# Softmax sums over pairs of steps, the output bias added in DRAM, and other projection weights

## What was changed

The value tiles no longer carry 64 columns of ones beside each head's values. VectorE adds the exponentials of two steps into a PAIR tile, and TensorE multiplies these pair tiles with ones, four steps at a time, in rounds that lie some rounds behind the context. One unit's sums are so copied with the next unit's context. The reciprocal is taken for two units at once, on 128 partitions. PT has 12 buffers where it had 8. SyncE copies the residual from DRAM to DRAM in 32 pieces, GpSimd issues 32 DMAs that add the bias to them there, each after the one before it has landed, and GpSimd's own additions are gone. The projection matmuls of a tile are spread over its rounds by other weights, and VectorE's divisions are placed by a running estimate of its backlog. The rest of the kernel is as before.

```diff
-        def V128(t):
-            return bfv((32 + 2 * t) * KB, 1024)
+        def VAL(t):
+            return bfv((32 + t) * KB, 512)
+
+        def PAIR(m):
+            return bfv((48 + 2 * (m % 8)) * KB, 1024)
...
+        PT_KB = (146, 148, 150, 152, 154, 156, 158, 160, 182, 184, 186, 188)
+
         def PT(n):
-            return bfv((146 + 2 * (n % 8)) * KB, 1024)
+            return bfv(PT_KB[n % 12] * KB, 1024)
...
-        def sum_steps(k):
-            return [m for n in ctx_steps(k) if n % 4 == 3 for m in range(n - 3, n + 1)]
+        def sum_group(k):
+            u, r = divmod(k - 7, 4)
+            if 0 <= u < 63 and r < 2:
+                return 2 * u + r
+            return None
+
+        def pairs_of(k):
+            return [m // 2 for m in ctx_steps(k) if m % 2 == 1]
 
 
         FILL_AT = {}
         for i_, ks in share.items():
-            left = 16
-            w8 = [{1: 3.4, 3: 3.4}.get(len(ctx_steps(k)), 2.4 if sum_steps(k) else 4.4)
-                  for k in ks]
+            w8 = [5.4 - len(ctx_steps(k)) - (sum_group(k) is not None) for k in ks]
             for j_, k in enumerate(ks):
-                c_ = round(left * w8[j_] / sum(w8[j_:]))
-                FILL_AT[k] = (i_, 16 - left, 16 - left + c_)
-                left -= c_
-
+                FILL_AT[k] = (i_, round(16 * sum(w8[:j_]) / sum(w8)),
+                              round(16 * sum(w8[:j_ + 1]) / sum(w8)))
+
+        COPY_AT = {8 + 7 * j_ // 2: j_ for j_ in range(32)}
...
-        DIV_AT, todo = {}, []
+        DIV_AT, todo, behind = {}, [], 0.0
         for k in range(258):
-            todo += [(m // 8, part) for m in sum_steps(k) if m % 8 == 7 for part in range(2)]
-            if todo and k not in last_of_tile:
-                DIV_AT[k] = todo.pop(0)
+            copied = [m // 8 for m in ctx_steps(k) if m % 8 == 7]
+            behind += 0.7 * len(copied) + 0.75 * len(pairs_of(k))
+            behind += (0.8 if k < 140 else 1.4) * (k in last_of_tile)
+            DIV_AT[k] = []
+            while todo and (behind < 1.3 or len(todo) > 5):
+                DIV_AT[k].append(todo.pop(0))
+                behind += {"sum": 0.45, "rec": 1.8, "mul": 0.9}[DIV_AT[k][-1][0]]
+            behind = max(0.0, behind - 1.9)
+            for u in copied:
+                if u:
+                    todo.append(("sum", u - 1))
+                if u and u % 2 == 0:
+                    todo += [("rec", u // 2 - 1), ("mul", u - 2), ("mul", u - 1)]
...
-                if n == 0:
-                    e.wait_ge(g_ones, 1)
                 e.wait_ge(a_exp, n + 1)
                 if st == 0 and u:
                     e.wait_ge(v_ctu, u)
@@ -610,22 +628,29 @@
                         for hh in range(2):
                             c = hh * 512 + k2 * 256
                             r = 64 * d + 32 * hh
-                            v = (2 * j2 + hh) * P + 32 * d
-                            e.matmul(CT_BANK[r:r + 32, 0:256],
-                                     V128(2 * st + k2)[:, v:v + 32],
+                            v = (2 * j2 + hh) * 64 + 32 * d
+                            m = e.matmul(CT_BANK[r:r + 32, 0:256],
+                                     VAL(2 * st + k2)[:, v:v + 32],
                                      PT(n)[:, c:c + 256], start=(st == 0 and k2 == 0),
                                      stop=(st == 7 and k2 == 1), skip_group_check=True)
-
-            def softmax_sums(n):
-                u, st = divmod(n, 8)
-                for k2 in range(2):
-                    for hh in range(2):
-                        c = hh * 512 + k2 * 256
-                        r = 64 * k2 + 32 * hh
-                        m = e.matmul(CT_BANK[r:r + 32, 256:512],
-                                     V128(2 * st + k2)[:, 64:96], PT(n)[:, c:c + 256],
-                                     start=False, stop=(st == 7), skip_group_check=True)
-                m.then_inc(p_ctx, 1)
+                if st == 7:
+                    m.then_inc(p_ctx, 1)
+
+            def softmax_sums(g):
+                if g == 0:
+                    e.wait_ge(g_ones, 1)
+                e.wait_ge(v_pair, 2 * g + 2)
+                for i in range(2):
+                    for k2 in range(2):
+                        for hh in range(2):
+                            c = hh * 512 + k2 * 256
+                            r = 64 * k2 + 32 * hh
+                            m = e.matmul(CT_BANK[r:r + 32, 256:512], onesb[:],
+                                         PAIR(2 * g + i)[:, c:c + 256],
+                                         start=(g == 126 and i == 0),
+                                         stop=(g % 2 == 1 and i == 1),
+                                         skip_group_check=True)
+                m.then_inc(p_sum, 1)
 
             def fill_bank_free(f):
                 if f == 0:
@@ -655,8 +680,8 @@
                         scores(n)
                 for n in ctx_steps(k):
                     context(n)
-                for n in sum_steps(k):
-                    softmax_sums(n)
+                if sum_group(k) is not None:
+                    softmax_sums(sum_group(k))
                 if k in FILL_AT:
...
+            e.wait_ge(v_ctu, 64)
+            softmax_sums(126)
+            softmax_sums(127)
...
+                if n >= 12:
+                    e.wait_ge(v_pair, (n - 12) // 2 + 1)
...
-                    V128(ORDER[g]).rearrange("p (k n) -> p k n", k=8)[:, :, 0:64],
-                    half(PS_A, g).rearrange("p (k n) -> p k n", k=8),
-                    bvbb.rearrange("p (k n) -> p k n", k=8)).then_inc(v_val, 1)
+                    VAL(ORDER[g]), half(PS_A, g), bvbb[:]).then_inc(v_val, 1)
...
             def copy_context(u):
-                e.wait_ge(p_ctx, 8 * u + 8)
+                if u < 64:
+                    e.wait_ge(p_ctx, u + 1)
+                e.wait_ge(p_sum, 2 * u)
                 if u >= 4:
                     e.wait_ge(v_nm, 2 * (u - 4) + 2)
                 e.tensor_copy(CTU(u), CT_BANK).then_inc(v_ctu, 1)
 
-            def divide(u, part):
-                qh, pj, qq = units[u]
-                if part == 0:
-                    e.wait_ge(v_ctu, u + 1)
-                    if u >= 2:
-                        e.wait_ge(v_nm, 2 * (u - 2) + 2)
-                    e.tensor_tensor(REC(u)[0:64, 0:256], CTU(u)[0:64, 256:512],
-                                    CTU(u)[64:128, 256:512], ALU.add).then_inc(v_sum, 1)
-                    e.wait_ge(v_sum, u + 1)
-                    e.reciprocal(REC(u)[0:64, 256:512],
-                                 REC(u)[0:64, 0:256]).then_inc(v_rec, 1)
-                    return
-                e.wait_ge(v_rec, u + 1)
-                for r in (0, 64):
-                    e.tensor_mul(CTXT(qh, pj)[r:r + 64, qq * 256:qq * 256 + 256],
-                                 CTU(u)[r:r + 64, 0:256],
-                                 REC(u)[0:64, 256:512]).then_inc(v_nm, 1)
+            def add_pair(m):
+                e.wait_ge(a_exp, 2 * m + 2)
+                if m >= 8:
+                    e.wait_ge(p_sum, (m - 8) // 2 + 1)
+                e.tensor_tensor(PAIR(m), PT(2 * m), PT(2 * m + 1), ALU.add).then_inc(v_pair, 1)
+
+            def divide(what, i):
+                if what == "sum":
+                    r = 64 * (i % 2)
+                    e.wait_ge(v_ctu, i + 2)
+                    if i >= 4:
+                        e.wait_ge(v_nm, 4 * (i // 2 - 2) + 4)
+                    e.tensor_tensor(REC(i // 2)[r:r + 64, 0:256], CTU(i + 1)[0:64, 256:512],
+                                    CTU(i + 1)[64:128, 256:512], ALU.add).then_inc(v_sum, 1)
+                    e.wait_ge(v_sum, i + 1)
+                elif what == "rec":
+                    e.wait_ge(v_sum, 2 * i + 2)
+                    e.reciprocal(REC(i)[:, 256:512], REC(i)[:, 0:256]).then_inc(v_rec, 1)
+                else:
+                    qh, pj, qq = units[i]
+                    s = 64 * (i % 2)
+                    e.wait_ge(v_rec, i // 2 + 1)
+                    for n, r in enumerate((0, 64)):
+                        e.tensor_mul(CTXT(qh, pj)[r:r + 64, qq * 256:qq * 256 + 256],
+                                     CTU(i)[r:r + 64, 0:256],
+                                     REC(i // 2)[s:s + 64, 256:512]).then_inc(v_nm, 1)
+                        e.wait_ge(v_nm, 2 * i + n + 1)
 
             def join_projection(w):
                 n, tm = divmod(w, 4)
                 e.wait_ge(p_w, w + 1)
-                e.wait_ge(g_bo, w + 1)
+                e.wait_ge(q_xc[tm], 16 * (n + 1))
                 e.tensor_tensor(XC(w), FILL_BANK, XC(w), ALU.add).then_inc(v_w, 1)
                 e.wait_ge(v_w, w + 1)
                 e.bn_stats(bns[tm][:, n * 6:(n + 1) * 6], XC(w)).then_inc(v_wst, 1)
 
             for k in range(258):
-                for m in sum_steps(k):
+                for m in ctx_steps(k):
                     if m % 8 == 7:
                         copy_context(m // 8)
```

(80 more changed lines are left out.)

## The computation

```python
def _L0_attn_ref(x, Wq, bq, Wk, bk, Wv, bv, Wo, bo):
    ...
    q = (x @ Wq + bq).reshape(B, S, NUM_HEADS, HEAD_DIM).transpose(0, 2, 1, 3)
    k = (x @ Wk + bk).reshape(B, S, NUM_KV_HEADS, HEAD_DIM).transpose(0, 2, 1, 3)
    v = (x @ Wv + bv).reshape(B, S, NUM_KV_HEADS, HEAD_DIM).transpose(0, 2, 1, 3)
    k = jnp.repeat(k, g, axis=1)
    v = jnp.repeat(v, g, axis=1)
    scores = jnp.einsum('bhqd,bhkd->bhqk', q, k) / np.sqrt(HEAD_DIM)
    attn = jax.nn.softmax(scores, axis=-1)
    ctx = jnp.einsum('bhqk,bhkd->bhqd', attn, v)
    ctx = ctx.transpose(0, 2, 1, 3).reshape(B, S, D_MODEL)
    return ctx @ Wo + bo
def _L0_ffn_ref(...):
    g = jnp.einsum('bsh,ih->bsi', hidden_state, Wg)
    u = jnp.einsum('bsh,ih->bsi', hidden_state, Wu)
    h = jax.nn.silu(g) * u
    return jnp.einsum('bsi,hi->bsh', h, Wd)
...
x = x + _L0_attn_ref(_layernorm(x, axis=-1), ...)
x = x + _L0_ffn_ref(_layernorm(x, axis=-1), ...)
```

## Baseline

| | |
|---|---|
| median of 3 runs | 1947.68 us (1941.13 to 1948.61) |
| profiled execution | 1939.09 us |
| its span, slowest core | 1937.3 us |
| whole span, busy | TensorE 1874.5 us (97%), VectorE 1194.9 us (62%), ScalarE 1096.5 us (57%), GpSimd 279.5 us (14%) |
| of 40.00 us from 420 us on, inside the attention loop | TensorE 39.15, VectorE 23.31, ScalarE 38.15, GpSimd 9.79 us; granted TensorE clock 1.00; DMA share 0.55 |
| of 40.00 us from 540 us on, in its second half | TensorE 39.80, VectorE 22.66, ScalarE 38.50, GpSimd 8.98 us; granted TensorE clock 1.00 |

### Its profile

How to read it: one execution, slowest core, us unless ns; L and a number is a source line. 1 busy time by engine, 2 the same in 40 slices (tenths; PEclk the granted TensorE clock), 3 DMA queues, 4 the chain that set the end, 5 groups by cost and what they waited for, 6 DMA issues and landing times.

```text
span 1937.3 us, 47493 instructions; the slowest of 8 cores (1920.4 to 1937.3 us)
## 1 busy us (share of the span) xinstructions
PE 1874.5 (97%) x17760; PEld 925.9 (48%) x17760; DVE 1194.9 (62%) x1913; ACT 1096.5 (57%) x1243; POOL 279.5 (14%) x459
## 2 busy tenths in 40 slices
PE   5998999999999999999999999999999989999997
PEld 3544555555555554444444444444444434444443
DVE  5723554556556667666666666666666656678667
ACT  2326998999999935444444444444444443525350
POOL 2011333323023300000000000000000000001012
PEclk9999999999999999999999999999999999999999
DMA  9644556664136676888888777777778687678967
GB/s 232 210 71 56 95 87 95 109 103 65 45 64 109 125 207 163 152 151 153 153 153 154 131 132 130 130 133 131 131 131 130 186 267 225 191 230 249 283 213 226
DMA packets 109997, 290.77 MB, mean 150 GB/s; under 512 B 14032, under 2 KB 42704, under 8 KB 96592
## 3 DMA queue, kind: packets, MB, share of 16 engines
q0 software_dynamic: 48864, 148.92, 45.7%
q1 hardware_dynamic: 60912, 138.81, 22.2%
HBM read 394.64 MB, written 60.82 MB: 235 GB/s over the span
## 4 chain that ended last, share of the span: by engine, by line
PE 89%; DMA 4%; DVE 3%; issue 2%; ACT 1%; SPq 1%; DVEq 0%; ACTq 0%; POOLq 0%
PE PS_C L753 14%; PE PS_B L753 14%; PE PS_A L753 11%; PE PS_D L614 7%; PE PS_D L556 5%; PE PS_B L846 5%; PE PS_C L846 5%; PE PS_D L846 4%; PE PS_A L846 4%; PE PS_D L645 3%; PE PS_B L547 3%; PE PS_D L625 3%; PE PS_A L534 3%; PE PS_C L594 2%; PE PS_A L594 2%
## 5 line engine op out<-in xcount | busy, mean ns | idle before, releaser
L753 PE MATMUL PS_B<-arena 128*128 128x512 bf16 x1280 | 302.4, 379 | 0.3 <-DVE arena L1225 0.3
L753 PE MATMUL PS_C<-arena 128*128 128x512 bf16 x1280 | 292.1, 379 | 0.0
L1001 ACT ACTIVATE arena<-arena 128x1024 bf16<-128x1024 bf16 x160 | 161.6, 1052 | 205.6 <-PE PS_C L846 77.6
L927 ACT ACTIVATE arena<-arena 128x1024 bf16<-128x1024 bf16 x256 | 255.1, 1047 | 0.0
L753 PE MATMUL PS_A<-arena 128*128 128x512 bf16 x1024 | 231.6, 379 | 0.7 <-DVE arena L1303 0.7
L1182 DVE TENSOR_TENSOR arena<-arena 128x1024 bf16<-128x1024 bf16 x320 | 215.3, 682 | 0.0
L753 PEld LDWEIGHTS PS_B<-arena 128*128 128x128 bf16 x1280 | 125.2, 98 | 151.3 <-issue 0.5
L753 PEld LDWEIGHTS PS_C<-arena 128*128 128x128 bf16 x1280 | 125.2, 98 | 151.0
L913 ACT ACTIVATE arena<-PS_A 128x1024 bf16<-128x1024 f32 x171 | 175.0, 1024 | 16.6 <-PE PS_A L594 15.6
L1250 DVE TENSOR_TENSOR arena<-arena 128x1024 bf16<-128x1024 bf16 x160 | 109.2, 689 | 117.9 <-ACT arena L1001 69.1
L913 ACT ACTIVATE arena<-PS_B 128x1024 bf16<-128x1024 f32 x171 | 175.1, 1024 | 9.5 <-PE PS_B L594 8.3
(11 more groups left out here) (136 smaller groups left out, 2387.4 us busy)
## 6 DMA issues: line engine op xcount, KB each, us to landing
arena<-dws SPq DMA_DIRECT2D x288, 256.0 KB, 4.9
arena<-gwt POOLq DMA_DIRECT2D x32, 1024.0 KB, 9.3
arena<-uwt POOLq DMA_DIRECT2D x32, 1024.0 KB, 9.3
dws<-dwt POOLq DMA_DIRECT2D x64, 512.0 KB, 11.5
arena<-xt SPq DMA_DIRECT2D x16, 1024.0 KB, 13.3
arena<-wq POOLq DMA_DIRECT2D x128, 128.0 KB, 4.3
arena<-wo POOLq DMA_DIRECT2D x96, 128.0 KB, 3.8
arena<-xt SPq DMA_DIRECT2D x32, 256.0 KB, 4.7
```

Source lines behind the costliest of these rows:

```text
L753: m = e.matmul(BK(bank), w[:, c * P:(c + 1) * P], factor_x(j, c), start=(first and c == 0), stop=(c == 7), skip_group_check=not first)
L927: e.activation(v, v, AF.Copy, bias=-128.0, scale=1.0).then_inc(a_cen, 1)
L1001: e.activation(dst, RG(ring_of(g, qt)), AF.Copy, bias=c, scale=1.0).then_inc(a_dcen, 1)
```

## Timing with the edit

Slower: a run takes 4.4% more time than it did.

The changed kernel takes 2036.79 us at the median (2023.44 to 2142.47 in 4 runs), the kernel before 1947.72 us. The ratio is 1.0443, with a 95% interval of 1.0379 to 1.0507: slower by over 4%. The run of 2142.47 us is disturbed (one half of the cores ran at a lower clock) and stands outside the ratio.

What follows compares the result with a forecast made beforehand. The prediction took TensorE to bound the attention loop, with ScalarE soon the limit. 20 us gained, less 3 for VectorE and 2 for the loop's end, made 15 us: 1932 us, range 1916 to 1950 us.

Steps and rivals of the forecast that it cites:

- the added DMAs replace loads and stores of the same residual and should fit: Residual and bias traffic: the added DMAs take the place of existing residual transfers and fit, with no time charged.
- the sum: Whole kernel: 20 us gained, less 3 for VectorE and 2 for the loop's end, 15 us in all.
- The way to slower that was named: GpSimd's queue: chained accumulating DMAs of 11.5 us delay query weights, 32 times 4.6 us, about 2080 us; slower had 0.15.
- the pair sums: Attention loop: TensorE loses 1024 of 2048 softmax-sum matmuls, 27 to 39 us; 20 us counted as gained.
- ScalarE's floor: Attention loop: 512 exponentials 0.92 us apart need 471 us, a limit just below TensorE's 479 us or less.
- the loop's length: Attention loop before the change: about 258 rounds of 1.96 us, 506 us.
- VectorE's term: Attention loop: VectorE, over 80% busy, empties the projection and context banks later at times; 3 us taken off.
- the end of the loop: Ahead of the output projection: last sums, a copy and divisions now stand there, costing 1 to 3 us.

## Afterwards

### Why the prediction was wrong

**The main cause of the slowdown is the bias in DRAM, and in it mostly the accumulating DMAs, which make TensorE's instruction fetches late.** Put alone on the old kernel, the bias part made it take 2027.2 us against 1940.9, a ratio of 1.045; the rest of the change, with the output bias left out, took 1927.6 us against 1940.1, a ratio of 0.992. In the changed kernel TensorE stands still for 80.2 us in waits that no semaphore ends, against 11.8 us before. Each of those over 1.5 us ends at the same remainder of TensorE's instruction number divided by 256, and the kernel fetches its instructions in DMA packets of 16 KB, one for every 256. On the slowest core TensorE goes on 1.0 to 2.3 us after the end of such a packet each time, and between 180 and 500 us these packets start 5.3 us at the median (at most 13.2 us) after TensorE has entered the 256 instructions ahead of them, against 2.5 us (at most 6.5 us) before the change. With neither copies nor accumulations these waits are 8.5 us, with the copies 28.2 us, with plain writes besides 50.7 us, with accumulations instead 80.2 us; the last scores of the loop come at 663.7, 688.4, 725.2 and 759.6 us.

**The step that failed: "the added DMAs replace loads and stores of the same residual and should fit".** That counted bytes. The DMA engines were 0.55 busy in the loop's first half, and the change took them to 0.87. The accumulating packets held them for 1657 us, a third of their time there, for 8 MB; the same bytes written plainly took 690 us, and SyncE's packets, which had carried the residual's loads and stores before, took 494 us before and still 638 us after. And what the sum forgot is that TensorE's own program comes over these engines. In the loop it uses up 256 instructions in 5.6 us when nothing holds it up, and the next 256 are fetched only in that time, so a fetch that starts some microseconds late stops it.

**The granted clock added to it.** The mean granted clock from 180 to 500 us was 0.99 before and 0.90 after, and score matmuls that took 280 ns at most took up to 418 ns. Sixteen projection matmuls that needed 1.04 us needed 2.08 us right after a stop of 4.4 us. Between the variant without bias DMAs and the changed kernel the last scores move by 95.9 us and the stops by 71.7 us; waits for VectorE are about the same in both, 18 us in the changed kernel and 19 us in the variant. The other 24 us are matmuls that took longer: between the first and the last scores TensorE was busy for 504.5 us against 481.1 us with the same matmuls, at a mean granted clock of 0.94 against 0.99. Behind the stops they ran at the lower of the two levels, 1.2 GHz. The Trainium skill, "TensorE: Matmul & The Clock Gate", section "What's actually happening", says that the clock gate sets TensorE's speed by how busy it has been. By that, the trace agrees: the matmuls behind a stop took twice as long.

**The way to slower that was named had the right DMAs and the wrong mechanism.** It let each accumulation wait for the last and so make GpSimd issue the weights late, with 2080 us at 11.5 us each. They landed in 8.7 us at the median, GpSimd did wait 124.0 us for them, and no wait of TensorE over weights shows. Without those waits the kernel still took 2011.9 us, 1.037 of the time before. It had been given too small a chance because its one price, the time to landing, was compared with the rounds between two DMAs; what they take from the others was not priced.

**Right in direction and about in size, in part by luck: the pair sums.** Twenty microseconds gained in the loop, three lost to VectorE and one to three at its end, 15 in all, were forecast. Without any bias DMA the last scores come 17.7 us sooner, TensorE's busy time up to them falls by 24.0 us (505.1 to 481.1), and the kernel is 0.8% faster, 12.5 us between the medians. That variant also moves less data in the loop than the kernel before and has 3.3 us fewer fetch stops, so a part of the gain, about that much, is not the pair sums'. ScalarE's floor held as well: exponentials came 0.90 to 0.91 us apart where nothing disturbed them, against 0.92 us in the sum.

**Mis-sized, and partly cancelling: VectorE and the loop's length.** VectorE's term was too small. In the variant without bias DMAs TensorE waits for VectorE for 13.7 us ahead of the loop's end, against 1.3 us before: 12.4 us more, where 3 were forecast. 3.8 us of it are one wait for a division where the output projection begins. VectorE was forecast to be busy for over 80% of the loop and was for 72% (364.4 of 503.5 us). The forecast took the loop before as 506 us; from the first to the last scores it lasted 521.3 us, and 503.5 us in the variant, where ScalarE was busy for 94% of it.

**Mis-sized: the end of the loop.** One to three microseconds were forecast; it costs 6.4 to 6.6 us, in TensorE's waits 4.1 us for VectorE's context copy (which stands behind divisions that had been put off) and 1.4 us for a division, and the first matmuls behind it run at the lower clock.

What stays open: what holds a fetch back ahead of its packet. The instruction packets themselves took about as long as before, 1.08 us on average after and 1.07 us before; they started later. The Trainium skill, "DMA: Bandwidth & Descriptors", section "Queues, rings and completion order", says that a DMA engine serves its queues in turn and finishes one packet, by its words typically some 9 to 17 descriptors, before it switches. It counts several descriptors to a packet, so a packet of the page can be several of the records here, which have 2048 bytes each. One accumulating DMA of 256 KB is 128 of these records, 8 on each of 16 engines if they are spread evenly, 3.2 us at 0.40 us each (an estimate from these records). A fetch that stands behind one or a few such groups would be late by what is seen, but the records don't name the engine, and no run here shows it. Why a copy in the loop costs 1.5% with a DMA share of only 0.57 isn't explained further either.

### What to carry to other kernels

TensorE's instructions are traffic too: a kernel with many short matmuls fetches 16 KB every few microseconds, and "issue" waits in the middle of a group of matmuls are the sign that other DMAs make it starve. Weigh a DMA by the time its packets hold the engines, not by its bytes, and accumulating ones at more than twice a plain one (1657 against 690 us for the same bytes here). When a change has two parts that only share a commit, cost each against its own resource: here one gained 0.8% and the other lost 4.5%.

### What was not expected of the hardware

- TensorE's stops lie at one fixed remainder of its instruction number modulo 256, in the kernel before too (3 to 5 of over 1.5 us there, on two cores).
- TensorE goes on 1.45 us at the median after the end of the instruction packet that it waited for, and in the loop that packet starts only once TensorE has entered the 256 instructions ahead of it.
- An accumulating DMA of 256 KB from DRAM to DRAM took packets of 2048 B of 405 ns on average, 1657 us of engine time for 32 of them; as plain writes the same bytes went in half as many packets and 690 us.
- 32 DRAM-to-DRAM copies of 256 KB, one at a time, made the loop's last scores come 24.7 us later (688.4 against 663.7 us) at a DMA share of 0.57 against 0.45.
- A reciprocal of 256 columns took 1747 ns on 128 partitions and 1745 ns on 64.
